# A causal attention layer: four held query stacks, loads within the projection, values two steps behind

### Which function is being tuned?

```python
qkv = jnp.einsum('bsh,oh->bso', hidden_states, w_qkv) + b_qkv
...
q = _rope(q, cos, sin)
k = _rope(k, cos, sin)
k = jnp.repeat(k, Q_PER_KV, axis=2)
v = jnp.repeat(v, Q_PER_KV, axis=2)
mask = _blocksparse_mask(S)
scores = jnp.einsum('bqhd,bkhd->bhqk', q, k) * SM_SCALE
scores = jnp.where(mask[None, None], scores, jnp.finfo(scores.dtype).min)
probs = jax.nn.softmax(scores, axis=-1)
ctx = jnp.einsum('bhqk,bkhd->bqhd', probs, v).reshape(B, S, HIDDEN)
out = jnp.einsum('bsh,oh->bso', ctx, w_dense) + b_dense
```

### Which lines change?

The query stacks shrink from all eight groups to four held ones, and the stores' part buffers and the mask constant move to the outer scope. The units of the projection are reordered: keys and the first two query units of the first half, keys and first query unit of the second half, then the rest, values last. SP loads the first group's stacks after the sixth rotated unit's store. The last unit's sum and rest go from GpSimd to VectorE, the value copies to ScalarE and VectorE, and the wait for all stores moves to the start of the next block. In the groups the values run two steps behind the scores with three probability buffers, the readout of the output moves one step back, SP instead of GpSimd writes the maxima rows, stacks are loaded two groups ahead, and the loops of PE and ScalarE over the middle groups are unrolled.

```diff
+    QG = QPK * S
+    LOADS = 2 * len(Q_PART)
+    HELD = 4
+    NPB = 4
...
+        no_later_in = sem("no_later_in")
+        part_out = [sem(f"part_out{s}") for s in range(NPB)]
+        qs = outer.enter_context(nc.sbuf_tensor(f"{name}_qs", [P, HELD * QG], BF16))
+        no_later = outer.enter_context(nc.sbuf_tensor(f"{name}_no_later", [P, CH], F32))
+        part = [outer.enter_context(nc.sbuf_tensor(f"{name}_part{s}", [P, 3, CH], BF16)) for s in range(NPB)]
+        wd_hi, wd_lo = (half[:, :, :].rearrange("p k w -> p (k w)")[:, 0:KT * H].rearrange("p (k h) -> p k h", k=KT)
+                        for half in (m.qkv_hi, m.qkv_lo))
+
+        def load_stacks(eng, g):
+            for a in range(len(Q_PART)):
+                rows = slice(a * HD, (a + 1) * HD)
+                eng.dma_start(ks[rows, g * S:(g + 1) * S], parts_dram[K_PART[a], g * HD:(g + 1) * HD, :]).then_inc(stack_in, 16)
+                eng.dma_start(qs[rows, g % HELD * QG:(g % HELD + 1) * QG].rearrange("d (h s) -> d h s", h=QPK),
+                              parts_dram[Q_PART[a], KV * HD + g * QPK * HD:KV * HD + (g + 1) * QPK * HD, :].rearrange(
+                                  "(h d) s -> d h s", h=QPK)).then_inc(stack_in, 16)
...
-            TURN = [n for n in range(UNITS) if n % FEATS < FEATS - 1]
+            ORDER = [(0, 0), (0, 1), (0, 2), (1, 0), (1, 1)] + [(0, j) for j in range(3, FEATS)] + [(1, j) for j in range(2, FEATS)]
+            TURN = [n for n, (c, j) in enumerate(ORDER) if j < FEATS - 1]
             number = {n: r for r, n in enumerate(TURN)}
-            KEYS = [r for r, n in enumerate(TURN) if n % FEATS == 0]
+            FIRST_GROUP = [r for r, n in enumerate(TURN) if ORDER[n][1] <= 1]
+            LAST = len(TURN) - 1
...
+            def place_values(copy, c):
+                copy(v_all[:, c * (CH // P):(c + 1) * (CH // P), :, 0:HD],
+                     xp[c][:, :].rearrange("p (t g d) -> p t g d", t=CH // P, g=KV)).then_inc(v_done, 1)
...
-                        if r == KEYS[-1] + 1:
-                            for k in KEYS:
+                        if r == FIRST_GROUP[-1] + 1:
+                            for k in FIRST_GROUP:
                                 sp.wait_ge(part_out[k % NPB], 16 * (k // NPB + 1))
-                            for a in range(len(Q_PART)):
-                                sp.dma_start(ks[a * HD:(a + 1) * HD, 0:S], parts_dram[K_PART[a], 0:HD, :]).then_inc(stack_in, 16)
-                    for s in range(NPB):
-                        sp.wait_ge(part_out[s], 16 * len(range(s, len(TURN), NPB)))
...
-                        if n - 1 in number:
+                        if n - 1 in number and number[n - 1] < LAST:
...
-                        if n - 2 in number:
+                        if n - 2 in number and number[n - 2] < LAST:
...
+                        if n == UNITS - 1:
+                            act.wait_ge(vt_done, 1)
+                            act.wait_ge(v_init, 2)
+                            place_values(nc.scalar.copy, 0)
...
+                    def last_turned(r):
+                        dve.wait_ge(sin_done, r + 1)
+                        dve.wait_ge(rest_done, r - 1)
+                        nc.vector.tensor_tensor(turned[r % 2][:, :], with_cos[r % 2][:, :], with_sin[r % 2][:, :],
+                                                ALU.add).then_inc(turned_done, 1)
+
+                    def last_rest(r):
+                        dve.wait_ge(p1_done, r + 1)
+                        dve.wait_ge(rest_done, r)
+                        dve.wait_ge(p3_done, r - 1)
+                        nc.vector.tensor_tensor(rest[r % 2][:, :], turned[r % 2][:, :], part[r % NPB][:, 0, :],
+                                                ALU.subtract).then_inc(rest_done, 1)
...
+                        if n == UNITS - 1:
+                            dve.wait_ge(vt_done, 1)
+                            dve.wait_ge(v_init, 2)
+                            place_values(nc.vector.tensor_copy, 1)
+                            last_turned(LAST)
+                        if n == UNITS:
+                            last_rest(LAST)
...
-            prob = [sb(f"prob{s}", [P, QPK, CH]) for s in range(2)]
+            PROBS = 3
+            prob = [sb(f"prob{s}", [P, QPK, CH]) for s in range(PROBS)]
...
-            def first_queries(eng, a):
-                eng.dma_start(qs[a * HD:(a + 1) * HD, 0:QG].rearrange("d (h s) -> d h s", h=QPK),
-                              parts_dram[Q_PART[a], KV * HD:KV * HD + QPK * HD, :].rearrange(
-                                  "(h d) s -> d h s", h=QPK)).then_inc(first_q_in, 16)
+
+            def queries(g):
+                return g % HELD * QG
 
             with nc.Block() as block:
                 @block.sync
                 def _(sp):
                     def load(g):
-                        for a in range(len(Q_PART)):
-                            rows = slice(a * HD, (a + 1) * HD)
-                            sp.dma_start(ks[rows, bass.ds(g * S, S)],
-                                         parts_dram[K_PART[a], bass.ds(g * HD, HD), :]).then_inc(stack_in, 16)
-                            sp.dma_start(qs[rows, bass.ds(g * QG, QG)].rearrange("d (h s) -> d h s", h=QPK),
-                                         parts_dram[Q_PART[a], bass.ds(g * (QPK * HD) + KV * HD, QPK * HD), :].rearrange(
-                                             "(h d) s -> d h s", h=QPK)).then_inc(stack_in, 16)
-
-
-                    for a in range(0, len(Q_PART), 2):
-                        first_queries(sp, a)
-                    sp.dma_start(no_later[:, :], m.dram["later"]).then_inc(no_later_in, 16)
+                        sp.wait_ge(stack_in, g * (16 * LOADS))
+                        if g >= HELD:
+                            sp.wait_ge(sc_done, (g - HELD + 1) * (NS * QPK))
+                        load_stacks(sp, g)
+
+                    for s in range(NPB):
+                        sp.wait_ge(part_out[s], 16 * len(range(s, len(TURN), NPB)))
                     sp.dma_start(wd_raw[:, :, :], m.dram["w_dense"][:, 0:KT // 2, :]).then_inc(dense_in, 16)
                     sp.dma_start(b_out[:, :], m.dram["b_dense"].rearrange("(a h) -> a h", a=1).broadcast_to([P, H])).then_inc(dense_in, 16)
-                    with sp.Fori(1, KV) as g:
-                        sp.wait_ge(stack_in, g * (16 * LOADS) - 16 * LOADS // 2)
-                        load(g)
-                    sp.wait_ge(wd_ready, KT // 2)
-                    sp.dma_start(wd_raw[:, :, :], m.dram["w_dense"][:, KT // 2:KT, :]).then_inc(dense_in, 16)
+                    def put_maxima(gn, h):
+                        sp.wait_ge(neg_read, gn * NCH + h + 1)
+                        for a in range(MROWS):
+                            sp.dma_start(qs[STACK + a:STACK + a + 1, queries(gn):queries(gn) + QG].rearrange(
+                                "a (h s) -> a h s", h=QPK)[:, :, h * CH:(h + 1) * CH],
+                                neg_turned[h][a * QPK:(a + 1) * QPK, :]).then_inc(neg_in[h], 16)
+
+                    for g in range(KV):
+                        if g == 0:
+                            load(1)
+                            put_maxima(0, 0)
+                        put_maxima(g, 1)
+                        if g + 2 < KV:
+                            load(g + 2)
+                        if g == KT // 2:
+                            sp.wait_ge(wd_ready, KT // 2)
+                            sp.dma_start(wd_raw[:, :, :], m.dram["w_dense"][:, KT // 2:KT, :]).then_inc(dense_in, 16)
+                        if g + 1 < KV:
+                            put_maxima(g + 1, 0)
...
-                    def put_maxima(gn, h):
-                        pool.wait_ge(neg_read, gn * NCH + h + 1)
-                        for a in range(MROWS):
-                            pool.dma_start(qs[STACK + a:STACK + a + 1, gn * QG:(gn + 1) * QG].rearrange(
-                                "a (h s) -> a h s", h=QPK)[:, :, h * CH:(h + 1) * CH],
-                                neg_turned[h][a * QPK:(a + 1) * QPK, :]).then_inc(neg_in[h], 16)
...
-                        values(g)
                         for u in range(NS):
                             if u in DIAGONAL:
                                 mask(g, u)
-                            if u == 1 and not first:
-                                put_maxima(g, 1)
+                            if u == 0:
+                                values(g)
                             if u == C0 - 1 and more:
                                 split_maxima(g + 1, 0)
-                            if u == C0 + 2 and more:
-                                put_maxima(g + 1, 0)
...
-                            pe.wait_ge(stack_in, gn * (16 * LOADS) + 16 * LOADS // 2)
-                            if isinstance(gn, int):
-                                pe.wait_ge(first_q_in, 16 * LOADS // 2)
+                            pe.wait_ge(stack_in, (gn + 1) * (16 * LOADS))
...
```

(107 more changed lines are left out.)

### What does the profiler show before the change?

How to read it: one execution, slowest core, us unless ns; L and a number is a source line. 1 busy time by engine, 2 the same in 40 slices (tenths; PEclk the granted TensorE clock), 3 DMA queues, 4 the chain that set the end, 5 groups by cost and what they waited for, 6 DMA issues and landing times. The chain is left out here.

```text
span 1265.6 us, 21609 instructions
## 1 busy us (share of the span) xinstructions
PE 1096.4 (87%) x5654; PEld 717.0 (57%) x5655; DVE 906.6 (72%) x1779; ACT 705.7 (56%) x1222; POOL 563.3 (45%) x574
## 2 busy tenths in 40 slices
PE   4979999999294899999997787999999938878597
PEld 3857777777182233333333676777777725467454
DVE  5878888886575888888861667988888846444632
ACT  3258788786142277777775132788788824424142
POOL 4336666665556244443331225566666554140200
PEclk9989999999597599999998889999999977989889
DMA  9367899754616440000000183789986471000001
GB/s 354 114 240 180 245 239 264 182 104 61 189 63 158 95 95 19 1 1 1 1 1 1 64 311 134 249 189 271 257 210 109 75 175 51 1 1 1 0 1 67
DMA packets 62798, 151.01 MB, mean 119 GB/s; under 512 B 12224, under 2 KB 17024, under 8 KB 58240
## 3 DMA queue, kind: packets, MB, share of 16 engines
q1 hardware_dynamic: 37440, 95.17, 22.2%
q0 software_dynamic: 22592, 50.27, 20.5%
q10 hardware_dynamic: 2688, 4.65, 1.1%
HBM read 104.89 MB, written 44.97 MB: 118 GB/s over the span
## 5 line engine op out<-in xcount | busy, mean ns | idle before, releaser
L829 POOL DMA_INDIRECT moe_acc_rows<-xn,moe_token_of x94 | 208.1, 2214 | 145.3 <-ACT xn L934 135.5
L2039 ACT ACTIVATE causal_prob<-causal_sc 128x512 f32<-128x512 f32 (+3 forms) x384 | 166.9, 492 | 70.5 <-PE causal_sc L1944 69.9
L989 DVE TENSOR_TENSOR moe_w_lo<-moe_raw,moe_w_hi 128x1536 fp32r<-128x1536 f32 x92 | 161.9, 1760 | 59.5 <-ACT moe_w_hi L923 59.2
L923 ACT CAST moe_w_hi<-moe_raw 128x1536 fp32r x92 | 135.7, 1475 | 75.7 <-issue 75.0
L1926 PE MATMUL causal_mx<-ks,causal_qs 96*128 (+4 forms) x384 | 131.5, 354 | 22.3 <-DMA causal_qs<-causal_parts 15.9
L853 PE MATMUL moe_gu<-moe_w_hi,xt_hi 128*128 128x512 f32 x282 | 149.5, 530 | 0.6 <-DVE moe_w_lo L989 0.6
L1944 PE MATMUL causal_sc<-causal_qs,ks 99*128 (+3 forms) x384 | 120.3, 334 | 1.9 <-ACT causal_prob L2039 1.7
L853 PE MATMUL moe_gu<-moe_w_hi,xt_lo 128*128 128x512 f32 x282 | 111.7, 396 | 0.0
L853 PE MATMUL moe_gu<-moe_w_lo,xt_hi 128*128 128x512 f32 x282 | 110.6, 392 | 0.0
L845 PE MATMUL moe_gu<-moe_raw,xn 128*128 x188 | 98.0, 603 | 1.5 <-DVE xn L965 1.5
L1870 POOL TENSOR_SCALAR_AFFINE_SELECT causal_prob<-causal_prob 128x512 f32<-128x512 f32 x64 | 40.8, 637 | 116.3 <-ACT causal_prob L2039 115.9
(11 more groups left out here) (321 smaller groups left out, 2721.0 us busy)
## 6 DMA issues: line engine op xcount, KB each, us to landing
moe_raw<-in_w_gu SPq DMA_DIRECT2D x34, 1024.0 KB, 6.2
moe_raw<-in_w_down SPq DMA_DIRECT2D x34, 512.0 KB, 8.3
causal_qs<-causal_parts SPq DMA_DIRECT2D x45, 128.0 KB, 3.6
moe_acc_rows<-moe_zeros SPq DMA_DIRECT2D x2, 2304.0 KB, 14.9
moe_acc_rows<-x SPq DMA_DIRECT2D x18, 256.0 KB, 2.3
moe_xn_rows<-xn SPq DMA_DIRECT2D x2, 2048.0 KB, 10.2
x<-moe_acc_rows SPq DMA_DIRECT2D x16, 256.0 KB, 6.9
xn<-moe_acc_rows ACTq DMA_DIRECT2D x16, 256.0 KB, 7.7
```

Source lines behind the costliest of these rows:

```text
L829: pool.indirect_dma_start(acc_rows[a], bass.IndirectOffsetOnAxis(ap=token_of[:, b - 3:b - 2].bitcast(U32), axis=0), out_rows[(b - 3) % OUT ...
L923: nc.scalar.copy(w_hi[1 - s][:, :, :], raw[:, bass.ds(at + SPLIT_AT, GU_COLS - SPLIT_AT)].rearrange("p (k n) -> p k n", k=SPLIT)).then_inc ...
L989: nc.vector.tensor_tensor(w_lo[1 - s][:, :, :], raw[:, bass.ds(at + SPLIT_AT, GU_COLS - SPLIT_AT)].rearrange("p (k n) -> p k n", k=SPLIT), ...
L2039: nc.scalar.activation(prob[u % 2][:, h, o:CH], sc[(u * QPK + h) % BANKS][:, o:CH], ACT.Exp, scale=SCALE).then_inc(exp_done, 1)
```

### How fast was the old version?

| what | us |
|---|---|
| median of 3 runs | 1269.8 |
| profiled execution, its time | 1267.42 |
| its span | 1265.6 |
| PE busy in the span | 1096.4 (87%) |
| VectorE busy | 906.6 (72%) |
| ScalarE busy | 705.7 (56%) |
| GpSimd busy | 563.3 (45%) |

### Faster or slower?

The kernel now needs 1.8% less time.

The changed kernel takes 1247.41 us, the median of 4 runs (two near 1245, two near 1249.5), against 1270.04 us before: a ratio of 0.9821, 95% interval 0.9803 to 0.9839, or 22.6 us less. The profiled execution took 1245.4 us.

A forecast was written before the change was run, and what follows sets the result against it. It took VectorE, busy 26.9 us of a 31.4 us group, as the limit. 9.5 us at the opening plus 19.5 us in the groups made 29 us off 1269.8: 1241 us, range 1227 to 1257.

The forecast's parts named there:

- The opening: Between projection and first group: queries loaded while PE projects and an earlier block end put the first maximum near 394.5, gaining 9.5 us.
- the 29 us of maxima: After the first maximum, ahead of the groups: the 30 us of maxima are bound by VectorE and stay.
- The groups: Groups of 31.4 us: most mask waits go, at most 4.5 us a group; 2.5 us taken for each of seven.
- The wait for the mask: In the groups: PE waits for GpSimd's mask before the values; lag, third buffer and moved row writes take most away.
- The last group: Last of the eight groups, which has no maxima: a gain of 2 us.
- The other side: Row writes queue behind twelve stack loads, each group waits some 4 us more, ending at 1273 us; slower chance 0.05.

### Why was the prediction right in its sum and too high in one term?

The main cause of the measured gain of 22.6 us is that PE waits less at two places, with about equal gains. At the opening of the attention block the gap between PE's last transpose and its first maximum fell from 15.87 to 6.41 us, mostly since the first group's queries are now loaded under the projection; with the first group's query loads alone put back to the opening it was 13.75 us, and the kernel took 1254.62 us instead of 1247.41. In the groups the stretch from the first score to the last output fell from 251.61 to 240.56 us, since PE no longer waits for the mask and for VectorE's maxima; with both parts of the change there undone (values one step behind again, and the rows of maxima written by GpSimd again) it was 254.85 us, 4.05 of them one group in which the clock fell, and the kernel took 1260.87 us.

**The opening, forecast -9.5 us: right.** It was read from one wait, that of the first maximum for the query loads, and from when those were issued. The gap fell by 9.46 us: 7.3 us of loads that now run under the projection and 2.1 us of the rest. The maximum itself came at 395.98 us, not at the forecast 394.5, since the projection ended 1.33 us later in the profiled execution; that the two numbers agree so closely is in part luck. The forecast that the 29 us of maxima behind it stay, bound by VectorE, held too (29.01 and 29.00 us), and when VectorE searched 128 columns only they took 22.42 us.

**The groups, forecast -2.5 us for each of seven: right in direction, mis-sized; measured -1.04.** This is the step of the prediction that failed in size. It asked which engines are not full and named VectorE (26.9 us of a 31.4 us group) as the limit, so that up to 4.5 us were to be had. It left out the first number of the same row: PE was busy 38.31 of 40 us, which leaves 1.3 us of idle time in a group. The change took 0.8 of it (over one whole group PE is busy 30.11 of 31.43 us before and 29.84 of 30.37 after) and 0.3 us of time that is shown as busy. The runs show which engine counts: with VectorE's share cut from 34.67 to 21.55 us of 40, a group of the changed kernel fell only from 30.38 to 29.13 us; with PE's matmuls for the maxima cut as well, to 25.84 us. That the first of these gave 1.25 us, with 0.5 us of PE's idle time left in a group, shows that 1.3 us was not a hard bound either: waits shorter than the shown length of a matmul hide in the busy time. What PE needs can be summed from its own rows in the changed kernel:

```profile
567.36 0.38 PE L1950 MATMUL causal_mx<-ks,causal_qs 96*128 96x512 bf16 x1
567.58 0.38 PE L1969 MATMUL causal_sc<-causal_qs,ks 99*128 99x512 bf16 x1
567.80 0.38 PE L1950 MATMUL causal_mx<-ks,causal_qs 96*128 96x512 bf16 x1
568.11 1.06 PE L1986 MATMUL causal_po<-causal_prob,causal_v_now 128*32 128x512 f32 x8
569.11 0.39 PE L1969 MATMUL causal_sc<-causal_qs,ks 99*128 99x512 bf16 x1
```

Matmuls of 512 columns start 0.22 us apart although each is shown with 0.38, and the values of a step take 1.09 us together with the 0.09 us ahead of them. A group has 36,864 columns of scores and maxima, 72 x 0.22 = 15.8 us; six wide steps of values, 6.5 us, and six narrower ones at the spacings of their rows, 4.0 us; and the turns of maxima and outputs, 1.7 us: an estimate of 28.0 us. From 31.4 us there were thus 3.4 to be had if PE never waited, and 2.4 are left after the change; beyond the 1.25 us that VectorE's shorter maxima gave, no run says which engine they wait for. The Trainium skill, TensorE: Matmul & The Clock Gate, in the section "Wait — 56ns, not 53.3ns?", gives a warm start-to-start time of 215.7 ns for 512 columns; the trace agrees, with 0.22 us.

**The wait for the mask was read from the wrong line.** The prediction quoted 15.1 us in 37 waits for GpSimd's mask. Those are waits of weight loads (PEld), most of which pass while the matmuls ahead of them still run. PE's own waits in the same stretch of the kernel before, 446 to 650 us, are two lines:

```profile
PE causal_po L1961 <- POOL causal_prob L1870: 4.7, 6, 0.9
...
PE causal_mx L1926 <- DVE causal_top_low L2073: 2.3, 11, 0.3
```

That is one wait of about 0.8 us for the mask in each group, and 0.36 us for VectorE's maxima. After the change the same view, 430 to 640 us, has no wait of PE at all. The timeline before the change says where the wait for the mask comes from:

```profile
566.02 1.62 POOL L1856 DMA_DIRECT2D causal_qs<-causal_neg_turned  x3 [0.64 <-ACT causal_neg_turned L2024]
567.64 0.65 POOL L1870 TENSOR_SCALAR_AFFINE_SELECT causal_prob<-causal_prob 128x512 f32<-128x512 f32 x1
...
568.34 0.64 PE L1961 MATMUL causal_po<-causal_prob,causal_v_now 128*32 128x256 f32 x8 [0.76 <-POOL causal_prob L1870]
```

GpSimd issues the three row writes for 1.62 us, the mask starts the moment it is done, and PE waits 0.76 us. Either part of the edit takes most of that wait away: with values two steps behind and the rows written by GpSimd PE has no wait for the mask, and with values one step behind and the rows written by SP it waits 0.25 us. With only the lag undone a group took 30.74 us, with only the row writes put back about 30.85, with both 31.33, against 30.38 as changed and 31.42 before the change. The two alone, 0.36 and 0.47 us, nearly add up to the 0.95 of both, so each has a share of its own besides that wait: with rows from GpSimd they came late for the second half's first score, where PE waited 0.25 to 0.41 us in most groups. The unrolled loops and the loads two groups ahead leave 0.1 us at most.

**The last group, forecast -2 us: too small; measured -3.1.** From its first score to the end of the last turn it took 31.44 us before and 28.37 after. It has no maxima between its steps, so PE reaches the values earlier and its waits for the mask are bare: 4.3 us in 8 waits before, none after. The lag alone makes this: with the lag undone it is 31.06 us, with the row writes put back 28.40. The first group gave 0.5 us beyond its period besides, about the one narrow step of values that the longer lag moves into the next group. With 0.2 us of scatter in the periods, the stretch less seven periods thus fell by 3.8 us, from 31.7 to 27.9.

**The other side, that row writes queued behind twelve stack loads hold up each group by 4 us, did not come.** In the middle of a group SP issued the rows 0.02 us after ScalarE's copy of them ended, and the loads behind them, and in none of the first seven groups did PE wait for them.

**The part behind the groups was not in the sum.** It gave 2.81 us, and 1.33 us were lost ahead of the first gap. Of the 2.81, 2.3 us are the dense product, which took 29.7 us in the kernel before and 27.34 us in the changed one, with the same work. The clock makes the difference. Two neighbouring matmuls of 512 columns, before and then after:

```profile
690.24 0.63 PE L220 MATMUL causal_yp<-causal_wd_hi,xt_lo 128*128 128x512 f32 x1
690.67 0.63 PE L220 MATMUL causal_yp<-causal_wd_hi,xt_hi 128*128 128x512 f32 x1
```

```profile
669.27 0.40 PE L220 MATMUL causal_yp<-qkv_hi,xt_lo 128*128 128x512 f32 x1
669.51 0.39 PE L220 MATMUL causal_yp<-qkv_hi,xt_hi 128*128 128x512 f32 x1
```

The first ten or so start 0.43 us apart before, where the granted clock was 0.66 from 680 to 690 us, and 0.23 us apart after, at a granted clock of 1.00 throughout. The product took 28.9 to 30.4 us in five of the six experiments and 27.3 in the sixth; with nothing but the query loads put back, so that the groups are those of the changed kernel, it took 29.7. It is therefore not counted as a gain of the change here. Nor is the 1.33 us a loss that is shown: PE's last transpose ended at 388.24 us before, and anywhere from 387.99 to 390.15 in the changed kernel and its experiments.

So the forecast sum was 9.5 + 17.5 + 2 = 29 us, and in the same terms 9.46 + 7.28 + 3.77 = 20.5 us came, the 3.77 being the last group, what the first gave beyond its period and the scatter. With 2.81 us behind the groups and 1.33 lost ahead this makes the 22.0 us between the two profiled executions. The time lies inside the range because the opening held and the range was wide; that some 1.5 us of the shortfall were made up outside the terms of the sum was luck.

### What carries over to other kernels?

Before pricing a removed wait, size it by the engine that does most of the work of that stage: its idle time first (here 1.7 of 40 us), then its work summed at the spacing of its rows, not at the shown length of one. Waits of weight loads are not waits of PE; look for the line of PE itself. A load whose data is written early can be moved under the stage that writes it, and the gain is then read straight from the one wait it ended.

### What was not expected of the hardware?

Three row writes issued by GpSimd took it 1.62 us and came 0.29 us late for PE, where SP issued the same three in 1.82 us without holding any engine that computes. With the values one step behind, though, PE waited 0.23 to 0.26 us for rows from SP too, once in each of six groups. The Trainium skill, DMA: Bandwidth & Descriptors, section "Issuing engine by pattern", says that transfers from the sync and scalar queues are generally faster than those from GpSimd; the trace agrees in that the issue began 0.02 us after ScalarE's copy had ended from SP and 0.29 us after it from GpSimd.

Short waits of PE may cost more than their length: in the kernel with both parts undone, two of 0.97 and 0.98 us, 1.8 us apart, were followed by 10 us at a mean granted clock of 0.68, and that group took 35.38 us where its neighbours took 31.3 to 31.4. It happened in one group of that profile and wasn't repeated, so that the waits caused it stays an inference.

From the end of the last output's turn to PE's first transpose of the dense product 1.07 or 1.08 us passed where SP writes the rows and 1.9 to 2.4 us where GpSimd does. No run looked into why.
